# Masks written into the score banks by ScalarE copies instead of TensorE transposes

## What was changed

The four mask transposes of a unit go. ScalarE copies the mask into the bank, for both score sets at once by a broadcast, and signals `seeded`; TensorE waits for it before the scores. The host lays the mask out with the queries on the partitions. The copy stands at the head of ScalarE's step (units 2 to 13), two stand at the start ahead of `k_high` and `q_high`, and two behind the steps. The warming matmuls are split and placed anew; one of six warmed units goes.

```diff
-START_WARM = (2560, 1024, 1536)
+START_WARM = (1024, 1536, 1024, 1536)
-WARM_UNITS = (0, 1, 7, 8, 11, 12)
+WARM_UNITS = (0, 6, 7, 10, 11)
@@ TensorE: scores(n)
-                if n >= 2:
-                    pe.wait_ge(shifted, n - 1)
-                if g == 0:
-                    pe.wait_ge(mask_in[i], 16)
-                if n in WARM_UNITS:
-                    keep_warm(UNIT_WARM, sc_ps[n % 2])
-
-                for p in range(2):
-                    for h in range(2):
-                        o = (2 * p + h) * P
-                        pe.matmul(sc_ps[n % 2][:, o:o + P], mask_sb[:, i, 2 * g + p, :], ident, is_transpose=True,
-                                  start=(o == 0), stop=False, skip_group_check=True)
+                pe.wait_ge(seeded, n + 1)
@@ TensorE: turn(n)
+                if n in WARM_UNITS:
+                    keep_warm(UNIT_WARM, pt_ps[n % 2])
@@ TensorE: the start
             keep_warm(START_WARM[0], sc_ps[0])
+            keep_warm(START_WARM[1], sc_ps[1])
+            pe.matmul(sc_ps[1][:, 0:P], zeros[:, :], zeros[:, :], start=False, stop=True, skip_group_check=True).then_inc(seedable, 1)
             turn_ctx(0)
-            keep_warm(START_WARM[1], sc_ps[0])
+            keep_warm(START_WARM[2], pt_ps[0])
...
-            keep_warm(START_WARM[2], sc_ps[0])
+            keep_warm(START_WARM[3], pt_ps[0])
@@ ScalarE
+            def seed_mask(n):
+                if not has(n, NU):
+                    return
+                i, g = divmod(n, NG)
+                if n == 0:
+                    act.wait_ge(seedable, 1)
+                if n >= 2:
+                    act.wait_ge(shifted, n - 1)
+                if g == 0:
+                    act.wait_ge(mask_in[i], 16)
+                nc.scalar.copy(sc_ps[n % 2][:, :].rearrange("p (a h k) -> p a h k", a=2, h=2),
+                               mask_sb[:, i, 2 * g:2 * g + 2, :].unsqueeze(2).to_broadcast([P, 2, 2, P])).then_inc(seeded, 1)
...
             x_copy(0)
+            seed_mask(0)
             k_high(0)
+            seed_mask(1)
             q_high(0)
...
             for k in range(14):
+                if k >= 2:
+                    seed_mask(k)
                 exponents(k - EXP_LAG)
                 sums_out(k - OUT_LAG)
...
+            seed_mask(14)
             heads_out(0)
             exponents(12)
+            seed_mask(15)
             exponents(13)
@@ host
-    masks = ....reshape(CORES, NT, 2, HP, 2, S, S).transpose(0, 2, 6, 1, 3, 4, 5)
+    masks = ....reshape(CORES, NT, 2, HP, 2, S, S).transpose(0, 4, 5, 1, 3, 2, 6)
```

More of the change, by code:

```diff
@@ L199, in xattn_ffn @@
         exped, pv_done, o_out = sem("exped"), sem("pv_done"), sem("o_out")
+        seedable, seeded = sem("seedable"), sem("seeded")
         on_done, on_turned, o_t_ok, wo_done, res_done = (sem(n) for n in ("on_done", "on_turned", "o_t_ok", "wo_done", "res_done"))
@@ L1153 @@
     xs, ctxs = tiles(x), tiles(ctx_1024)
-    masks = np.asarray(mask_Bx16xSxS2_ff0).reshape(CORES, NT, 2, HP, 2, S, S).transpose(0, 2, 6, 1, 3, 4, 5)
+    masks = np.asarray(mask_Bx16xSxS2_ff0).reshape(CORES, NT, 2, HP, 2, S, S).transpose(0, 4, 5, 1, 3, 2, 6)
     masks = masks.reshape(CORES, P, NT, HP, P)
```

## The computation

```python
s1 = jnp.einsum('bhqd,bhkd->bhqk', q1, k1) * SCALE + attn_mask
s2 = jnp.einsum('bhqd,bhkd->bhqk', q2, k2) * SCALE + attn_mask
attn = softmax(s1) - lam * softmax(s2)
out = einsum('bhqk,bhkd->bhqd', attn, v)     # per-head RMS norm, then W_o
x = x + out @ W_o
# experts: relu(x_norm @ keys) * top-4 sigmoid gates, @ values; x = x + that
```

## Baseline

| | us |
|---|---|
| median of 3 runs | 104.89 (103.24 to 114.2) |
| profiled execution, its own time | 102.76 |
| its span (slowest core; the others from 99.1) | 101.0 |
| TensorE busy in the span | 94.3 (93%) |
| VectorE busy | 64.9 (64%) |
| ScalarE busy | 38.6 (38%) |
| TensorE, mask transposes (line 370), 64 of them, summed | 9.8 |
| ScalarE, exponentials (line 660), 16 of 128x512 | 9.6, 0.601 each |
| granted TensorE clock | 1.00 on every core |

### Its profile

One profiled execution on the slowest core, in us unless ns is written; L12 is line 12 of the kernel. 1 busy time (PEld: TensorE's weight loads), 2 busy tenths in 40 slices (PEclk: granted clock), 3 DMA queues, 4 the chain that ended last, 5 costly groups with the idle time before them and its releaser, 6 DMA issues.

```text
span 101.0 us, 2494 instructions; the slowest of 8 cores (99.1 to 101.0 us)
## 1 busy us (share of the span) xinstructions
PE 94.3 (93%) x1007; PEld 77.0 (76%) x1007; DVE 64.9 (64%) x204; ACT 38.6 (38%) x90; POOL 11.3 (11%) x26
## 2 busy tenths in 40 slices
PE   6379999999999999999999999999999999999990
PEld 2045778899988989989999988557887776887880
DVE  0079977975629987957894776997844933453401
ACT  3212763441356938180411383633233254231000
POOL 7000012000017528200000014000000000000000
PEclk9999999999999999999999999999999999999999
DMA  2999999963000000000000000000000000010001
GB/s 24 203 219 250 293 330 361 295 196 117 21 0 0 6 0 3 6 0 0 6 0 0 0 0 6 0 0 3 0 6 0 0 0 0 0 58 0 0 0 52
DMA packets 2443, 6.21 MB, mean 61 GB/s; under 512 B 288, under 2 KB 1472, under 8 KB 2176
## 3 DMA queue, kind: packets, MB, share of 16 engines
q1 hardware_dynamic: 2144, 5.65, 19.6%
q10 hardware_dynamic: 288, 0.40, 1.5%
HBM read 5.79 MB, written 0.26 MB: 60 GB/s over the span
## 4 chain that ended last, share of the span: by engine, by line
PE 77%; DVE 13%; DMA 5%; ACT 2%; issue 1%
PE bank L523 15%; PE bank L418 12%; PE bank L389 12%; PE bank L400 9%; PE bank L493 8%; PE bank L370 7%; DMA x_all<-in_x 5%; PE bank L508 4%; PE bank L448 3%; DVE xn L831 1%; PE bank L312 1%; PE bank L351 1%; ACT os_all L672 1%; DVE qm_lo L848 1%; DVE stats L818 1%
## 5 line engine op out<-in xcount | busy, mean ns | idle before, releaser
L523 PE MATMUL bank<-ew,ghid 128*128 128x128 f32 x128 | 17.0, 280 | 0.0
L868 DVE TENSOR_REDUCE rowmax<-bank 128x8 f32<-128x512 f32 x16 | 11.0, 689 | 8.8 <-PE bank L389 8.8
L1026 DVE TENSOR_TENSOR ghid<-bank,hid 128x512 f32<-128x512 f32 x16 | 10.8, 688 | 8.5 <-PE bank L508 7.0
L523 PEld LDWEIGHTS bank<-ew,ghid 128*128 128x128 f32 x128 | 15.3, 191 | 1.2 <-issue 1.1
L418 PE MATMUL bank<-v_sb,p_f 128*128 128x36 f32 x128 | 15.9, 270 | 0.0
L418 PEld LDWEIGHTS bank<-v_sb,p_f 128*128 128x128 f32 x128 | 15.5, 192 | 0.1
L710 ACT ACTIVATE hid<-bank 128x512 f32<-128x512 f32 x16 | 9.6, 598 | 10.6 <-PE bank L493 5.4
L389 PEld LDWEIGHTS bank<-k_hi,qm_hi 32*128 32x128 f16 x128 | 11.1, 93 | 3.0 <-issue 2.7
L389 PE MATMUL bank<-k_hi,qm_hi 32*128 32x64 f16 x128 | 13.1, 189 | 0.2 <-DVE qm_lo L848 0.2
L389 PE MATMUL bank<-k_hi,qm_lo 32*128 32x64 f16 x128 | 12.9, 188 | 0.0
L389 PE MATMUL bank<-k_lo,qm_hi 32*128 32x64 f16 x128 | 12.9, 188 | 0.0
(11 more groups left out here) (125 smaller groups left out, 129.0 us busy)
## 6 DMA issues: line engine op xcount, KB each, us to landing
mask_sb<-in_mask SPq DMA_DIRECT2D x4, 512.0 KB, 11.4
ew<-in_keys SPq DMA_DIRECT2D x1, 1024.0 KB, 10.9
ew<-in_values SPq DMA_DIRECT2D x1, 1024.0 KB, 16.4
x_all<-in_x SPq DMA_DIRECT2D x2, 128.0 KB, 5.0
lam_in<-in_lam_rows SPq DMA_DIRECT2D x1, 256.0 KB, 11.1
spread<-in_spread SPq DMA_DIRECT2D x1, 256.0 KB, 16.6
out<-x_all SPq DMA_DIRECT2D x2, 128.0 KB, 1.7
first_sb<-in_ctx_first ACTq DMA_DIRECT2D x1, 194.0 KB, 4.9
```

The costliest lines, as they stand in the source:

```text
L523: mm = pe.matmul(y_ps[c][:, t * P:(t + 1) * P], ghid[n % FR][:, o:o + P], values_sb[:, f * P:(f + 1) * P], start=(f == 0 and t == 0), stop ...
L868: nc.vector.tensor_reduce(rowmax[n % PR][:, :], sc_ps[n % 2][:, :].rearrange("p (a k) -> p a k", k=S), AX.X, ALU.max).then_inc(maxed, 1)
L1026: nc.vector.tensor_tensor(ghid[n % FR][:, :], g_ps[n % 2][:, :], hid[n % FR][:, :], ALU.mult).then_inc(gated, 1)
```

## Expected

TensorE was taken to bound the attention units, 2.65 us each; delays and savings summed to +6.2 us, taken as +4 because VectorE hides some stalls, from 104.89 to 108.9 us, range 104.5 to 112.0.

## Measured

Slower: a run takes 39.1% more time than it did.

The changed kernel takes 143.33 us (median of 3 runs, 143.27 to 143.4) against 104.89 us before. The ratio is 1.391 with a 95% interval of 1.385 to 1.397; ratios here leave out executions in which one die ran slower than the other or the time stood over 1.5% above the fastest, so they are not quotients of the medians. Slower was forecast, but +4 us and not +38.

What follows compares the result with a forecast made beforehand.

Steps and rivals of the forecast that it cites:

- the removal priced as pure saving: Attention units: 0.44 us of mask transposes leaves TensorE in each of 16 units, 7.0 us, plus one 0.22 us warming block.
- the warming blocks: Warming matmuls on TensorE: one 0.22 us block goes, counted as 0.2 us less in the sum.
- ScalarE's order as a cause of waits: Even steps from 4 on: mask copy behind sums, which awaits attend; TensorE idles 1.4 us instead of 0.44 of transposes, +0.95.
- steps 6 and 8: ScalarE's steps that also hold a cast of expert weights, another 0.6 us by estimate; about +3.0 us together.
- The forecast sum of all delays and savings: Whole kernel: +1.0 +0.3 +2.0 +3.0 +1.0 -0.9, less 0.2 for the warming block, +6.2 us.
- The start about 1 us later: Start: ScalarE stops at unit 0's masks, landing at about 9.9 us, ahead of `k_high`; first scores about 1.0 us later.
- VectorE hiding some of it: Whole kernel: some stalls hide behind VectorE, so +4 us is taken instead of +6.2.

## Afterwards

### Why the prediction was right in direction and wrong in size

**Main cause.** The change took 0.44 us of transposes (four matmuls) per unit away from TensorE, and TensorE's clock hung on that work. With the transposes left out of the kernel before and nothing else changed but the opening of the bank, the clock fell from 2.4 to 1.2 GHz inside the units on every core, on five of them 7 to 9 us after the last wait, and the time rose from 103.15 to 128.54 us. Filling the changed kernel's start with warming matmuls and copying its masks earlier, together, left it at 125.41 us; with zero matmuls of like length also put back in every unit it took 106.21 us. On the slowest core of the changed kernel the granted clock is 0.50 from about 17 to 105 us; a unit's scores, turn and attend take 4.06 us there and took 2.21.

**The step that failed: the removal priced as pure saving.** The prediction took 16 times 0.44 us and a warming block off as 7.2 us gained, every other matmul at its old duration. Measured, the removal alone cost 25.4 us. The trace before had a hint of the risk: granted clock 1.00 throughout, but with TensorE busy nearly all the time and with zero matmuls spread over the units to keep it so. The times had another: one of the three executions before took 114.2 us. No clock is on record for it, but a later execution of the same kernel took 115.71 us with one core's mean clock at 0.88 and the others' at 1.00. The prediction held the warming blocks for 0.2 us of cost and gave no term to the clock, and its range therefore had no room for a time above 112 us. That the direction came out right is in part luck: the waits that were to make the kernel slower are the smaller part of the loss, about 12.5 of 38 us.

**ScalarE's order as a cause of waits: right.** The prediction said that the next unit's mask copy stands behind the copy of sums, which waits for TensorE's last work of the step, 1.4 us idle in every even step from 4 on. Steps 10 and 12 show 1.15 us each, steps 6 and 8, with a cast of expert weights in them, 1.80 and 2.02 us (forecast: 2.0), each from attend's end to the next scores, and all such waits together 9.9 us on the slowest core. With the copies moved one step earlier the kernel took 130.81 us, so ScalarE's order cost about 12.5 us. The forecast sum of all delays and savings, +6.2 us, is for a kernel at full clock; no run with these waits kept that clock, so the sum stays untested.

**The start about 1 us later: right, and its effect missed.** `k_high` moved from 9.88 to 11.15 us, behind masks that landed at 10.5. But TensorE was idle for 3.3 of the 6 us from 10 us on, and the fall of the clock came just behind. This is a second way to lose the clock: with only such a late start added to the kernel before, transposes kept, five of eight cores lost it in the profiled execution, one of them until about 90 us (a span of 135.2 us, where core 0, which kept it, took 101.0), and the median time was 137.03 us. With the start of the changed kernel filled by warming matmuls the clock fell 7 to 10 us later and the time was 140.35 us: in the changed kernel the start sets when the clock falls, not whether.

**VectorE hiding some of it: not seen.** The prediction let 2.2 us of the stalls vanish behind VectorE. VectorE's busy time is unchanged (64.2 for 64.9 us) and its waits for scores grew from 8.8 to 40.6 us; it was not the limit in the slow stretch.

A rough account, over kernels before of 103.15 to 104.89 us: leaving the transposes out costs 25.4 us; the changed kernel, with the late start, ScalarE's copies and their order, is another 14.8 us slower (143.33 less 128.54), and 12.5 us goes back when the order alone is mended. The terms are not independent: most of what the removal costs is time at the lower clock, and the late start alone can cost that much as well (137.03 us in the median).

The Trainium skill, "TensorE: Matmul & The Clock Gate", section "Part 4: PE-mode transpose", says that transposes do not count as busy for the clock as other matmuls do. If the f32 mask transposes had counted for nothing, taking them out would have left the clock alone or helped it. It fell on all eight cores, so here the measurement decides: these transposes did hold it.

The same page, section "A second HAM failure mode: psum-queue depth-cycling", says that frequent very short pauses between groups of matmuls can cost the clock. In the changed kernel with its start filled and its masks copied earlier, core 0 lost the clock at a single wait of 1.1 us, and cores 3 and 5 lost it at about 25 and 23 us with no wait recorded from 10 us on, so pauses do not explain it there.

**What stays open.** No run shows why the units, with the transposes in them, keep a full clock but did not bring a lost one back on core 1, what in a unit's mix (narrow score matmuls, 36 columns in attend, f32 weights) counts for the clock, or why some cores recovered around the second projections and others did not. Nor was the changed kernel run with the work put back but its waits left in. In the run with the work put back the wait at unit 8 also shrank, from 1.1 to between 0.6 and 0.7 us; on the cores that had lost the clock at that wait, it does not tell the work from the shorter wait.

### What to carry to other kernels

Before taking work off TensorE, look at its granted clock and at what keeps it there. If the kernel carries zero matmuls to hold the clock, as this one does, its useful work may be close to what holds it, and useful work removed may have to be replaced by other work, so that the gain is nothing. Price such a change twice, once at each clock level, and give the lower one a chance of its own; here a unit's scores, turn and attend took 2.21 us at the one and 4.06 at the other. An outlier among the times before, here 114.2 us, is a reason to look at the clock of every core.

A copy moved to another in-order engine inherits all that stands before it there: put it ahead of any instruction that waits for the engine it feeds.

### What the runs showed of the hardware

- The clock fell with TensorE recorded busy for 8 of 8 us before it (14 to 22 us at 1.00, transposes left out, core 3; from 22 to 26 us it was 0.58).
- The two levels are both steady in the same code: in the kernel before with a late start, 14 to 60 us ran at 1.00 on core 0 (640 matmuls in 46 us) and 16 to 60 us at 0.50 on core 1 (333 matmuls in 44 us).
- At half clock not every matmul takes twice as long: scores went from 0.80 us to between 1.39 and 1.46, turn from 0.59 to 1.04, attend from 0.82 to 1.55.
- On the slowest core of the changed kernel the clock came back only behind the wide expert matmuls, at about 105 us. Cores 3, 4 and 7 had it for 3 to 7 us in between, from 23 to 25 us on.
- A full clock held through short waits in the kernel before: core 3 waited 0.9 us in all for its first scores, at most 0.6 us at once, and stayed at 1.00.
